# Moving 21 query projections into the first head's score stream, and the split of the row maxima from VectorE to GpSimd

**Profiler page.** The page is one execution under the profiler, slowest core; times in us unless marked ns, Lnnn a source line. Parts: engine busy times, 40 slices in busy tenths (PEclk is TensorE's granted clock), DMA queues, the critical chain, the costliest instruction groups (busy, mean ns, idle before and its releaser), DMA issues.

```text
span 1623.8 us, 36129 instructions; the slowest of 8 cores (1614.6 to 1623.8 us)
## 1 busy us (share of the span) xinstructions
PE 1448.5 (89%) x11209; PEld 787.7 (49%) x11296; DVE 1253.1 (77%) x1651; ACT 1063.0 (65%) x1716; POOL 106.3 (7%) x188
## 2 busy tenths in 40 slices
PE   2779967999999997999999999968999999999997
PEld 2555422555565554555565555543434444444443
DVE  4757368888898987888898888904888888888861
ACT  2433232787787776877787776866767777777720
POOL 1210000000000000000000000001222000000011
PEclk9899977999999999999999999988999999999999
DMA  6981012322424224131230200016777666666675
GB/s 166 190 213 40 14 25 27 63 38 51 71 46 76 38 50 88 29 77 38 50 79 13 48 14 2 15 27 189 204 224 225 190 195 193 188 190 184 193 199 157
DMA packets 86019, 167.29 MB, mean 103 GB/s; under 512 B 28192, under 2 KB 34496, under 8 KB 85248
## 3 DMA queue, kind: packets, MB, share of 16 engines
q1 hardware_dynamic: 65344, 104.03, 22.8%
q0 software_dynamic: 20496, 60.96, 17.9%
HBM read 154.30 MB, written 35.65 MB: 117 GB/s over the span
## 4 chain that ended last, share of the span: by engine, by line
PE 73%; DVE 9%; DMA 8%; issue 5%; ACT 2%; SPq 1%; POOL 1%; DVEq 0%; ACTq 0%; POOLq 0%
PE ps L945 15%; PE ps L868 15%; PE ps L998 12%; PE ps L971 10%; PE ps L915 8%; DMA xts<-xt 4%; PE ps L842 4%; DVE mx L1226 4%; PE ps L832 3%; DMA qh<-m 2%; PE ps L886 2%; PE ps L895 2%; DMA wkr_sb<-wkr 1%; PE ps L821 1%; PE ps L948 1%
## 5 line engine op out<-in xcount | busy, mean ns | idle before, releaser
L1066 ACT ACTIVATE et<-ps 128x512 bf16<-128x512 f32 x1088 | 582.0, 604 | 214.3 <-PE ps L945 142.2
L1226 DVE TENSOR_REDUCE mx<-ps 128x1 f32<-128x1024 f32 (+3 forms) x640 | 645.2, 1057 | 90.8 <-PE ps L868 71.9
L945 PE MATMUL ps<-qh,ka 115*128 115x512 bf16 (+3 forms) x1280 | 397.6, 359 | 18.6 <-DMA qh<-m 15.8
L868 PE MATMUL ps<-ka,qh 112*128 112x512 bf16 (+1 forms) x1152 | 348.5, 383 | 49.2 <-DVE mx L1226 34.4
L971 PE MATMUL ps<-xnTq,w1c 128*128 128x512 bf16 x1003 | 241.8, 382 | 10.6 <-DMA w1c<-w1bf 9.5
L915 PEld LDWEIGHTS ps<-va,et 128*128 128x128 bf16 x4352 | 209.8, 98 | 83.2 <-issue 21.4
L915 PE MATMUL ps<-va,et 128*128 128x65 bf16 x4352 | 241.3, 194 | 4.7 <-issue 2.1
L945 PEld LDWEIGHTS ps<-qh,ka 115*128 115x128 bf16 x1280 | 122.5, 99 | 120.1 <-issue 58.3
L1102 ACT ACTIVATE t<-ps,b1t 128x512 f32<-128x512 f32 x128 | 86.7, 678 | 120.1 <-PE ps L971 120.1
L971 PEld LDWEIGHTS ps<-xnTq,w1c 128*128 128x128 bf16 x1024 | 100.9, 99 | 132.5 <-issue 14.3
L868 PEld LDWEIGHTS ps<-ka,qh 112*128 112x128 bf16 x1152 | 92.0, 98 | 147.2 <-issue 121.5
(11 more groups left out here) (104 smaller groups left out, 1241.7 us busy)
## 6 DMA issues: line engine op xcount, KB each, us to landing
w1c<-w1bf SPq DMA_DIRECT2D x128, 256.0 KB, 4.0
w2c<-w2bf SPq DMA_DIRECT2D x128, 256.0 KB, 3.8
xtile<-xb SPq DMA_DIRECT2D x32, 512.0 KB, 6.9
w1bf<-w POOLq DMA_DIRECT2D x8, 1024.0 KB, 12.1
w2bf<-w POOLq DMA_DIRECT2D x8, 1024.0 KB, 9.3
xts<-xt POOLq DMA_DIRECT2D x32, 256.0 KB, 5.6
rsd<-os POOLq DMA_DIRECT2D x32, 256.0 KB, 4.6
rl<-rsd POOLq DMA_DIRECT2D x32, 256.0 KB, 5.4
```

What stands on the lines that cost most here:

```text
L868: ins = e.matmul(bank[:, m:m + wd], QH[0:112, hd % 3, oi * 128:(oi + 1) * 128], KA[0:112, hd % 4, at + m:at + m + wd], start=True, stop=no ...
L945: ins = e.matmul(bank[:, at:at + w], KA[0:115, h % 4, kt * 128:(kt + 1) * 128], QH[0:115, h % 3, q0:q0 + w], start=True, stop=not own)
L1066: e.activation(weights(U)[:, 0:w], bank[:, 0:w], AF.Exp, scale=SCALE96).then_inc(s_ex, 1)
L1226: e.reduce_max(MX[:, oi, at:at + 1], slot(n)[:, 0:w], axis=AX.X).then_inc(s_mx, 1)
```

**Timings so far.**

- time, median of 3: 1630.34 us (1623.13 to 1630.99)
- profiled execution: 1625.57 us, span of the slowest core 1623.8 us
- TensorE (PE): 1448.5 us busy, 89%
- VectorE (DVE): 1253.1 us, 77%
- ScalarE (ACT): 1063.0 us, 65%
- GpSimd (POOL): 106.3 us, 7%
- chain that ended last: PE 73%, DVE 9%, DMA 8%, issue 5%, ACT 2%

**Reference program.**

```python
q_c, q_r = heads(xn @ Wq, 64), rope(heads(xn @ Wqr, 32))
latent   = xn @ Wkvd                                   # 256 wide
k_c, v   = heads(latent @ Wku, 64), heads(latent @ Wvu, 64)
k_r      = rope(xn @ Wkr)                              # one for all heads
scores   = concat(q_c, q_r) @ concat(k_c, k_r).T / sqrt(96)   # causal
m        = scores.max(-1)
attn     = exp(scores - m) / (exp(scores - m).sum(-1) + exp(lobo))
out      = x + (attn @ v) @ Wo + ffn(xn)               # T = 4096, E = 1024
```

**Patch.** The query projections of blocks 1 to 3 for pairs 1 to 7 (21 of 32) leave stage 1 and become items of the score stream: twelve ahead of the values and of the first unit, nine more after every third unit of the first head. ScalarE copies them as before. `WQ` is placed at the end of its area so that it lives on into attention, in memory that the attention tile `YT` (among others) uses later; the load of a head's queries and the first use of that memory wait for them. VectorE now only negates the row maxima out of the transposed bank; GpSimd makes the three bf16 parts in four instructions and issues the casts of the feed-forward weights, one after each of 18 splits. The semaphore of the three rows is divided into one for each half. The scheduler's own durations for these steps are changed with them.

```diff
+LATE = (1, 2, 3)
...
     def block(b):
-        return [("q", b, oc) for oc in range(8)] + [(k, b, g) for g in range(2) for k in ("qa", "qb")]
+        return [("q", b, oc) for oc in range(1 if b in LATE else 8)] + [(k, b, g) for g in range(2) for k in ("qa", "qb")]
...
-    out = [("value", 0, i) for i in range(8)]
+    late = [("query", pair, b) for pair in range(1, 8) for b in LATE]
+    out = late[:12] + [("value", 0, i) for i in range(8)]
+    late = late[12:]
     for U, (h, qb, tiles, last) in enumerate(units):
...
+        if late and U % 3 == 2:
+            out.append(late.pop(0))
         out.append(("st", U))
...
             else:
                 _, h, half = items[i]
-                if h >= 1 and (h - 1, half) not in mrow:
-                    return
-                t_dve = max(t_dve, rp[items[i]] + 0.1, mrow.get((h - 1, half), 0)) + 1.35
-                rd[i] = m3[h, half] = t_dve
+                t_dve = max(t_dve, rp[items[i]] + 0.1) + 0.3
+                rd[i] = t_dve
+                m3[h, half] = max(t_dve, mrow.get((h - 1, half), 0)) + 2.5
...
-            t_pe += 0.48
+            t_pe += 1.8 if stream[i][0] == "query" else 0.48
...
         def load_q(h):
+            if h >= 2:
+                e.wait_ge(s_kev, copied("query", h // 2, LATE[-1]))
...
-        for i, (to, of, j) in enumerate(casts):
-            e.wait_ge(s_ex, 44 * i + 8)
-            e.dma_start(out=to[j * 512:(j + 1) * 512, :],
-                        in_=of[j * 512:(j + 1) * 512, :]).then_inc(s_wf, 16)
...
+        for k in range(2 * H):
+
+            h, half = k // 2, k % 2
+            m, rest, d = MR[:, 0, :], MR[:, 1, :], M3[:, half, :, :]
+            e.wait_ge(s_neg, k + 1)
+            if h >= 1:
+                e.wait_ge(s_mrow[half], 48 * h)
+            after(e.tensor_copy(d[:, 0, :], m))
+            after(e.tensor_tensor(rest, m, d[:, 0, :], ALU.subtract))
+            after(e.tensor_copy(d[:, 1, :], rest))
+            e.tensor_tensor(d[:, 2, :], rest, d[:, 1, :], ALU.subtract).then_inc(s_m3, 1)
+
+            if 2 <= k < 2 + len(casts):
+                to, of, j = casts[k - 2]
+                e.dma_start(out=to[j * 512:(j + 1) * 512, :],
+                            in_=of[j * 512:(j + 1) * 512, :]).then_inc(s_wf, 16)
...
+            elif STREAM[n][0] == "query":
+                _, pair, b = STREAM[n]
+                for dc in range(8):
+                    ins = e.matmul(bank, WQ[:, dc, pair * 128:(pair + 1) * 128],
+                                   XNQ[:, dc, b * 512:(b + 1) * 512],
+                                   start=(dc == 0), stop=(dc == 7))
+                ins.then_inc(s_kv, 1)
...
-        def split_max(n):
+        def negate_max(n):
 
             _, hd, half = RING[n]
-            m, d = slot(n)[0:8, 0:128], M3[:, half, :, :]
             e.wait_ge(s_rp, n + 1)
-            if hd >= 1:
-                e.wait_ge(s_mrow, 48 * (2 * hd + half - 1))
-            after(e.tensor_scalar(d[:, 0, :], m, -1.0, None, ALU.mult))
-            after(e.scalar_tensor_tensor(MR[:], m, -1.0, d[:, 0, :], ALU.mult, ALU.subtract))
-            after(e.tensor_copy(d[:, 1, :], MR[:]))
-            e.tensor_tensor(d[:, 2, :], MR[:], d[:, 1, :], ALU.subtract).then_inc(s_m3, 1)
+            if 2 * hd + half >= 1:
+                e.wait_ge(s_m3, 2 * hd + half)
+            e.tensor_scalar(MR[:, 0, :], slot(n)[0:8, 0:128], -1.0, None, ALU.mult
+                            ).then_inc(s_neg, 1)
...
             if n >= 2:
                 e.wait_ge(s_yf, n - 1)
+            if h == 2 and qb == 0:
+                e.wait_ge(s_kv, PASSED.index(("query", 7, LATE[-1])) + 1)
```

More of the change, by code:

```diff
@@ L74, in place @@
         return at.get(step)
-    while len(pe) < 104 or len(read) < len(pe):
+    while len(pe) < 56 + len(blocks) or len(read) < len(pe):
         options = []
@@ L112, in projection_orders @@
                                                       range(4 * q[1], 4 * q[1] + 4))), 1, "step", q)
-        if done_block < 48:
+        if done_block < len(blocks):
             q = blocks[done_block]
@@ L285, in advance_sp @@
             else:
+                if q[1] >= 2:
+                    if ("query", q[1] // 2, LATE[-1]) not in copied:
+                        return
+                    t_sp = max(t_sp, copied["query", q[1] // 2, LATE[-1]])
                 if q[1] >= 3:
@@ L347, in ready_st @@
                 need.append(mrow.get((h, qb // 2)))
-        elif U >= 2:
+        elif U >= 2 and kind != "query":
             need.append((st if kind == "key" else pv).get(last_of[2 * U - 3]))
@@ L463, in build_program @@
     s_wqt = [sem(f"wqt{i}") for i in range(4)]
-    s_ini, s_qh, s_mrow = sem("ini"), [sem("qh0"), sem("qh1")], sem("mrow")
+    s_ini, s_qh = sem("ini"), [sem("qh0"), sem("qh1")]
+    s_mrow = [sem("mrow0"), sem("mrow1")]
     s_st, s_ex, s_pv, s_yf = sem("st"), sem("ex"), sem("pv"), sem("yf")
@@ L467, in build_program @@
                                       sem("m3"))
+    s_neg, s_ph = sem("neg"), sem("ph")
     s_kv, s_kd = sem("kvproj"), sem("kdma")
@@ L506, in build_program @@
             WKR = sb(p, "wkr_sb", [128, 8, 64], BF16)
-            WQ = sb(p, "wq_sb", [128, 8, 1024], BF16)
             WQR = sb(p, "wqr_sb", [128, 8, 512], BF16)
@@ L511, in build_program @@
             RT = sb(p, "ropetmp", [128, 4, 512], F32)
+            WQ = sb(p, "wq_sb", [128, 8, 1024], BF16)
         with ExitStack() as a:
@@ L517, in build_program @@
             KS = sb(a, "kstage", [128, 2048], BF16)
-            YT = sb(a, "ytok", [128, 2, 16, 128], BF16)
             MX = sb(a, "mx", [128, 16, 4], F32)
@@ L521, in build_program @@
             M3 = sb(a, "m3", [8, 2, 3, 128], BF16)
-            MR = sb(a, "mr", [8, 128], F32)
+            MR = sb(a, "mr", [8, 2, 128], F32)
             RY = sb(a, "ry", [128, 2, 4, 2], F32)
+            YT = sb(a, "ytok", [128, 2, 16, 128], BF16)
             W1C = sb(a, "w1c", [128, 6, 8, 128], BF16)
@@ L620, in load_max @@
                            ].rearrange("p (t c) -> p t c", c=128),
-                    in_=M3[:, half, i, :]).then_inc(s_mrow, 16)
+                    in_=M3[:, half, i, :]).then_inc(s_mrow[half], 16)
         def load_keys(pair, half):
@@ L656, in sp_program @@
             e.wait_ge(s_qh[i], 384)
-        e.wait_ge(s_mrow, 1536)
+        for i in range(2):
+            e.wait_ge(s_mrow[i], 768)
         e.wait_ge(s_kd, 448)
@@ L756, in pool_program, with after @@
             + [(wobf, wod, i) for i in range(2)]
-        for i, (to, of, j) in enumerate(casts):
-            e.wait_ge(s_ex, 44 * i + 8)
-            e.dma_start(out=to[j * 512:(j + 1) * 512, :],
-                        in_=of[j * 512:(j + 1) * 512, :]).then_inc(s_wf, 16)
+        done = 0
+        def after(ins):
+            nonlocal done
+            done += 1
+            ins.then_inc(s_ph, 1)
+            e.wait_ge(s_ph, done)
+        for k in range(2 * H):
[12 more added lines that the diff above has]
+                            in_=of[j * 512:(j + 1) * 512, :]).then_inc(s_wf, 16)
         e.wait_ge(s_row, 48)
@@ L851, in ring @@
             if n >= 2:
-                e.wait_ge({"max": s_mx, "tr": s_m3}.get(RING[n - 2][0], s_kev), COUNT[n - 2])
+                if RING[n - 2][0] == "key":
+                    e.wait_ge(s_kev, copied(*RING[n - 2]))
+                else:
+                    e.wait_ge({"max": s_mx, "tr": s_neg}[RING[n - 2][0]], COUNT[n - 2])
             if RING[n][0] == "max":
@@ L940, in scores_of @@
             if tiles[0][0] == 0 and qb % 2 == 0:
-                e.wait_ge(s_mrow, 48 * (2 * h + qb // 2 + 1))
+                e.wait_ge(s_mrow[qb // 2], 48 * (h + 1))
             for kt, at, w in tiles:
@@ L1074, in stream @@
                 into = KS[:, 512 * (part % 4):512 * (part % 4) + 512]
-                bank = bank[:, :]
+            elif kind == "query":
+                into = QC[:, pair, part * 512:(part + 1) * 512]
             else:
@@ L1230, in ring @@
                     if hd >= 1:
-                        e.wait_ge(s_m3, 2 * hd + half - 1)
+                        e.wait_ge(s_neg, 2 * hd + half - 1)
                     e.reduce_max(MF[:, half, :], MX[:, 8 * half:8 * half + 8, :], axis=AX.X
@@ L1234, in ring @@
             elif RING[n][0] == "tr":
-                split_max(n)
-        def split_max(n):
+                negate_max(n)
+        def negate_max(n):
             _, hd, half = RING[n]
-            m, d = slot(n)[0:8, 0:128], M3[:, half, :, :]
             e.wait_ge(s_rp, n + 1)
-            if hd >= 1:
-                e.wait_ge(s_mrow, 48 * (2 * hd + half - 1))
-            after(e.tensor_scalar(d[:, 0, :], m, -1.0, None, ALU.mult))
-            after(e.scalar_tensor_tensor(MR[:], m, -1.0, d[:, 0, :], ALU.mult, ALU.subtract))
-            after(e.tensor_copy(d[:, 1, :], MR[:]))
-            e.tensor_tensor(d[:, 2, :], MR[:], d[:, 1, :], ALU.subtract).then_inc(s_m3, 1)
+            if 2 * hd + half >= 1:
```

(3 more changed lines are left out.)

**Outcome.** Change in run time: -4.8%.

The changed kernel takes 1554.43 us (median), the kernel before 1630.66 us beside it: a ratio of 0.952 with a 95% interval of 0.944 to 0.960, some 76 us less. One execution of the changed kernel took 1652.87 us with one die at a lower clock, and such slow executions are left out of every ratio here. The forecast was 1606 us with a range of 1590 to 1622 us: the direction was right, the gain three times what was counted.

A forecast was written before the change was run, and what follows sets the result against it. The prediction took TensorE to bound the end of the projection stage and VectorE's row maxima the first head. Its terms, -34 + 12 + 5 - 6 = -23 us from 1623 to 1631 us, gave 1606 us, range 1590 to 1622 us.

The forecast's parts named there:

- The first stage: Projection stage, bound by TensorE at its end: taking 21 query projections out was counted as 34 us gained.
- The sum: The forecast's total over the kernel: -34 + 12 + 5 - 6 = -23 us, from times of 1623 to 1631 us.
- The reserve held back for VectorE's rotations: Projection stage: rotations on VectorE come closer to being the limit, so 34 us counted from 37.8 us of projections.
- The first head: Score stream beside the row maxima: 18 moved projections, 32.4 us against 20.5 us of idle TensorE, counted as 12 us lost.
- The fear that a projection of 1.8 us starves VectorE: First head: a projection outlasts one maximum of 1.22 us and will starve VectorE at times; 12 us lost counted there.
- The last three projections: The last three moved query projections fall where TensorE is the limit, counted as 5 us lost.
- The heads: From 300 us on, TensorE waits 23.1 us for maxima and 5.3 us for splits; relieving VectorE was counted as 6 us back.
- the one row that names the maxima's rows: Scores' 15.8 us wait for the maxima's rows, which a longer way through GpSimd can lengthen, mostly outside the steady heads.

**Why the prediction had the direction right and the size wrong.**

**The main cause.** The kernel fell from 1630.66 to 1554.43 us chiefly because each of the later heads became shorter, 51.6 us to 47.5 us on core 6 (from the split of one head's second half to that of the next); from the first split to the last, attention lost 59.8 us. The larger part of this came from the order of the work. Before, the rows of a head's second half were split 12.7 us into the head's stream, just ahead of the unit that needs them, and the stream stood still: from that unit's predecessor to it passed 5.6 us, where 0.7 us pass now. The changed order makes that split at the start of the head. With this order and all of the split still on VectorE the kernel took 1566.96 us and 48.8 us a head; with the changed kernel's scheduler made to put the split late again it took 1675.11 us in the profiled execution, though the queries were moved and VectorE relieved. Part of that last loss is the casts behind each split; in the heads without casts the late split alone made a head 51.4 us long, against 47.2 us.

**The first stage: counted 34 us, measured 24.0 us.** The sum took 37.8 us of projections out of a stage that TensorE bounds and got most of it back. On core 6 attention opens 24.0 us earlier. The reserve held back for VectorE's rotations was too small: from 120 to 160 us TensorE is now busy 32.12 of 40 us at a granted clock of 0.87, where it had 36.57 us at full clock, and its waits for the rotations grew from 2.9 to 7.9 us.

**The first head: counted 12 us lost beside the maxima, measured 4.4 us.** From the opening of attention to the first head's second split passed 67.4 us before and 71.8 us after, with 18 projections in between. The fear that a projection of 1.8 us starves VectorE was too great. TensorE had idle time and a low clock there, busy 47.5 of 67.4 us at 0.73 of full speed; with the projections it was busy 67.3 of 71.8 us at 0.95, and a score matmul of 512 columns beside them took 379 ns instead of 508. The Trainium skill, in "TensorE: Matmul & The Clock Gate" (Part 1: The HAM clock gate), says that the throttled state is the default and that activity releases it; the trace agrees, with 0.73 in the idle version of this stretch and 0.95 in the busy one. The last three projections, counted at 5 us more, lie in the time from the first head's second split to the next head's, which shrank from 53.1 to 49.4 us.

These two terms were both off, but together they make 17 us of gain where the sum has them, and 19.6 us where they were measured: that they nearly cancel is luck.

**The heads: counted 6 us, measured about 60 us. This is the step that failed.** It priced the relief of VectorE by the rows that name VectorE as what TensorE waits for: 23.1 us for maxima and 5.3 us for splits. Two things were wrong in that.

- It took the order as given. The change also told the scheduler that VectorE spends 0.3 us on a split instead of 1.35 and need not hold it for the rows of the head before, and that moved the split within the order of every engine. These lines of the scheduler alone, in the kernel before, with the split still wholly on VectorE, brought 1599.25 us and a head of 49.7 us.
- It read the stream's stop from the one row that names the maxima's rows, 15.8 us in 8 waits. In most heads that wait has another name: TensorE's order holds ring items ahead of the stopped unit, so the idle time is booked on maxima and, 4.40 us at a time, on ScalarE waiting for scores.

**What each part is worth.** The moved queries alone, scheduled with the old durations, took 1584.46 us: 26 us of the first stage, and heads of 50.3 us. The split alone took 1629.95 us, no gain at all: GpSimd issues a 1 MB cast right behind it, the scores that need the rows start 6.7 us after the rows' last issue, and TensorE waits 4.44 us for them in one head. With the casts moved behind the other half's splits it took 1580.52 us. In the changed kernel the casts are as badly placed, but the split comes 14 us ahead of the unit that needs it, and the delay is hidden. With the lead there, the relief counts: the same order with the split on VectorE (and the casts at their old pace) takes 12.5 us more, 1566.96 against 1554.43 us, and 1.3 us more a head. The two were not timed beside each other; by their ratios to the kernel before (0.962 and 0.952) the difference is some 16 us, and the intervals just overlap. So the times of the parts do not add up: the split, worth nothing alone, is worth 12.5 us once the rows come early.

Where the casts hold nothing up, the gains of a head do add up. The scheduler's new durations take a head from 51.6 to 49.7 us; the relief is worth 1.3 us, from 49.7 to 48.4 us with all queries in the first stage (casts moved) and from 48.8 to 47.5 us with the queries moved; and moving the queries is worth 0.9 us in heads that hold none of them, from 49.7 to 48.8 us and from 48.4 to 47.5 us. The three make 4.1 us, the whole of 51.6 to 47.5.

**What stays open.** How much of a head's gain is the stop at that one unit, no run separates. With the queries moved and the old durations (1584.46 us), and with the queries moved and the new ones but the split on VectorE (1566.96 us), the same work runs on the same engines and only the order differs: 50.3 and 48.8 us a head, with no stop left in either but in two heads of the first. Nor does the place of the split decide it alone: in the four kernels with the whole split on VectorE it stands behind 17, 8 or 9, 6 and 0 units of its head, and a head takes 51.6, 49.7, 50.3 and 48.8 us. What else in the order makes a head shorter was not tried.

**What to carry to other kernels.**

Where a scheduler in the program fixes the order, a change to its durations is a change of the order, and has to be priced as one: look at how far ahead of its use each produced row stands, and not only at what the waits name. Here a stop of TensorE, which works through a fixed order, showed more surely in the consumer's gap (4.40 us of ScalarE at one unit, and about as much in most heads) than in the row of the resource that was late. And small transfers on the critical path should not be issued next to a bulk transfer, as the casts were here; if they must, give them more lead than the bulk transfer takes.

**What the runs showed of the hardware.**

Three transfers of 2 KB each, issued one after another from SyncE, were held up by a 1 MB cast that GpSimd issued 0.2 us after the first: TensorE stood 4.44 us, where in heads 10 to 13, without casts, it did not wait for them. With the casts moved away from these transfers, TensorE's waits for them fell from 42.2 us in 10 times to 5.1 us in 2. The Trainium skill, in "DMA: Bandwidth & Descriptors" (Issuing engines are not separate DMA queues), says that transfers from the sync and gpsimd queues run on the same 16 engines and interleave; the trace agrees, in that another issuing engine gave no protection. The stop then costs more than its length. With the split on GpSimd, a cast behind it and all queries in the first stage, these are the 2 us stretches of head 5 from within the stop on (PEclk is the figure after the busy times), and a score matmul of 512 columns before and after it:

```profile
554.10:556.10 2.00, 0.00 (x0) 0.00 (x0) 0.00 (x0) 0.00 (x0) 0.00 (x0) 1.00 0.46 121
556.10:558.10 2.00, 1.34 (x14) 1.01 (x15) 0.00 (x0) 0.60 (x1) 0.00 (x0) 0.70 0.45 78
558.10:560.10 2.00, 2.00 (x7) 0.87 (x6) 1.24 (x2) 0.49 (x1) 0.00 (x0) 0.50 0.00 0
...
549.97 0.38 PE L987 MATMUL ps<-qh,ka 115*128 115x512 bf16 x1
...
558.54 0.63 PE L987 MATMUL ps<-qh,ka 115*128 115x512 bf16 x1
```

After the idle stretch TensorE is granted 0.50, its 1.2 GHz level, and the matmul takes 0.63 us instead of 0.38.
